# Order of work around the stage changes of a two-block transformer kernel: product 4 ahead of 3, tail tile and closing sums later, residual stores on GpSimd's queue

## Chip, cores and metric

One NeuronCore of a Trainium2 chip runs the whole program. The metric is the device time of one execution in microseconds (us). Smaller is better.

## What is computed

x is 8 sequences x 256 tokens x 1024. Two blocks follow each other, each with a residual:

```python
gate = x @ W_gate.T + lora(x; A_gate, B_gate, adapter of the sequence)   # 2752 wide
up   = x @ W_up.T   + lora(...)
act  = silu(gate) * up
x1   = x + act @ W_down.T + lora(act; A_down, B_down)
logits = x1 @ Wr.T + 5 * onehot(language)          # 8 experts, top 2, softmax
out  = x1 + x1 @ W.T + 2 * einsum(h(x1; A), gates, B)
```

Everything is float32. Biases and norms do not occur.

## The kernel before

**Halves and stages.** The tokens go in two halves of 1024 (two chunks of 512). Each half runs three stages: GATE (22 pairs of weight tiles, for gate and up), DOWN (12 pairs in three groups of four; a pair makes two 128-row tiles of the residual) and OUT (5 pairs; pair 0 holds routing and the experts' A). 2752 is 21 full tiles and a tail of 64 rows; the tail of gate and up share one tile, pair 0 of GATE.

**Seven products.** A pair is a 2x2 block product done with seven block products in place of eight (Winograd's form). "P3.7" is product 7 of pair 3. Products 5, 6, 7 and 3 use sums of weight blocks; the activations have seven sums or blocks too ("variants", one region of `xv` for each product number). For float32 accuracy each operand is split into a high and a low part and each product has three passes of matmuls (`wv_hi*xv_hi`, `wv_hi*xv_lo`, `wv_lo*xv_hi`): 12 matmuls of 128x512, or 9 in the last group of DOWN, whose depth is three tiles.

**Who does what.** TensorE (PE) multiplies. ScalarE (ACT) rounds: `wv_hi<-stage` or `<-sums`, `xv_hi<-...`, and `keep` copies a finished bank to `xb` (all through one copy helper, L986). VectorE (DVE) makes the low parts (`rest`, L1317), adds banks onto results (`add`, L1320), makes weight and activation sums (`less`, L1323) and products (`times`, L1326). GpSimd (POOL) only issues DMAs, apart from routing's small tile. SyncE (SP) issues the loads. Every queue runs in order, and each engine waits on semaphores.

**What sets the order.** `schedule` and `down_schedule` write out the order of products and low-rank terms (ORDER); every engine walks through the same list. A product's number in its stage is its step. At each step ACT and DVE work four steps ahead (`ahead`, four slots of `wv`):

```python
def ahead(half, n):          # DVE
    if n + WRING < STEPS:
...
        split_step(half, st, n + WRING - BEFORE[st])   # low part of the weights, then weight sums
    if n - 1 in V_AT:
        split_v(half, *V_AT[n - 1])                    # low part of a variant's piece
```

ACT rounds at step n what is to be split. V_STEPS tells at which steps of DOWN the pieces of each variant, loaded back from DRAM (`act_dram`), are rounded (ACT at the step, DVE one step later). At step n DVE first adds product n's bank to the residual (`evict`, so it waits for the end of product n), then does `ahead`.

**Around the stage changes.** `act_tail` (ACT, four instructions) and `tail_product` (DVE, a multiplication and a memset) finish the tail tile. `make_t` makes four activation sums of each pair of tiles; POOL stores them (`store_variant`). `round_ad` and `split_ad` prepare the adapters' A for `ldown_part` ("L0", "L1", "L2": 32, 32 and 24 matmuls), which waits for `ad_ready` and for variants 1, 5, 2 and 3 of its group. `up_term` ("B8.21") adds the low-rank part in the last group, and its eviction follows it. `store_x1` stores the residual x1 to `out`; x_sum 5 and x_sum 4 of OUT, which overwrite x1, wait for those stores. PREPARE says at which step of OUT and GATE the sums of variants 6, 7, 4 and 3 are made (`prepare`: DVE sums, ACT rounds, DVE splits). P0.7 of a stage needs `keep` of P0.6, which stands on ACT behind the rounding of those variants.

**Banks.** Product 4 accumulates onto 7's bank, 7 onto 6's and 6 onto 1's, 3 onto 5's; P10.1 uses the bank of P8.4, and waits until that is evicted.

## Time and profile before

| | |
|---|---|
| median of 3 runs | 1673.24 us (1673.14 to 1674.75) |
| the profiled execution, and its span | 1675.52 us, 1673.8 us |
| busy: PE, PE weight load, DVE, ACT, POOL | 96%, 78%, 70%, 40%, 8% |
| mean granted TensorE clock | 0.984 |
| stage starts, first half: DOWN, OUT | 478.5, 724.8 us |
| stage starts, second half: GATE, DOWN, OUT | 843.5, 1303.7, 1551.9 us |

PE is all but full, so what counts is where it stands still and where its clock is not the full one. A clock of 1.00 is 2.4 GHz, one of 0.50 is 1.2 GHz. The busy time of PE includes the matmuls at either clock.

### The profile page before, as it was taken

What the parts mean: (1) busy time and instruction counts of PE and PEld (TensorE: products, weight loads), DVE (VectorE), ACT (ScalarE), POOL (GpSimd) and SP (SyncE); (2) the same over time, 40 slices, a digit from 0 to 9 for tenths busy, and PEclk for the clock granted to TensorE, in tenths of its full rate; (3) what the DMA queues carried; (4) which work ended last, traced back from release to release, by engine and by line L of the source; (5) the groups of instructions that cost most, each with busy time, mean ns of one, the idle gap of its engine ahead of it and who ended that gap; (6) DMA issues with size and microseconds to landing.
All of it is one profiled execution on the core that took longest, in us unless ns stands there. A gap on an engine that the chain in (4) does not pass through costs nothing.

```text
span 1673.8 us, 19725 instructions
## 1 busy us (share of the span) xinstructions
PE 1600.2 (96%) x6904; PEld 1305.7 (78%) x6904; DVE 1167.7 (70%) x1810; ACT 665.8 (40%) x1094; POOL 135.8 (8%) x218
## 2 busy tenths in 40 slices
PE   6999999999989999989998999999999899999899
PEld 4778888888877878768777788888888688787687
DVE  7666666666686868787596666666666968687864
ACT  5533333333352424344355333333334524252432
POOL 4001000000110000000200001000110100000011
PEclk9999999999999999999999999999999999999999
DMA  5225233333464534223722343333335644433154
GB/s 193 69 101 207 105 107 120 115 105 104 157 241 137 177 93 147 89 88 129 159 63 97 104 166 107 108 104 104 110 111 190 231 142 139 118 113 123 56 139 74
DMA packets 99779, 210.98 MB, mean 126 GB/s; under 512 B 9794, under 2 KB 42818, under 8 KB 99682
## 3 DMA queue, kind: packets, MB, share of 16 engines
q1 hardware_dynamic: 79104, 147.48, 26.8%
q0 software_dynamic: 18272, 53.86, 10.5%
q10 hardware_dynamic: 2306, 8.39, 1.3%
q8 instruction: 56, 0.92, 0.2%
q14 instruction: 41, 0.34, 0.1%
HBM read 152.54 MB, written 60.03 MB: 127 GB/s over the span
## 4 chain that ended last, share of the span: by engine, by line
PE 73%; DVE 11%; issue 7%; DMA 4%; ACT 3%; SPq 1%; ACTq 0%; DVEq 0%; POOL 0%; POOLq 0%
PE chain L884 29%; PE cd L884 11%; PE bc L884 11%; PE chain L836 9%; PE bc L836 4%; PE cd L836 3%; DMA stage<-w_down 3%; DVE xv_lo L1317 3%; PE ex L854 2%; DVE wv_lo L1317 2%; DVE xr L1323 1%; DVE xr L1320 1%; ACT wv_hi L986 1%; DVE sums L1323 1%; PE bc L898 1%
## 5 line engine op out<-in xcount | busy, mean ns | idle before, releaser
L1317 DVE TENSOR_TENSOR wv_lo<-stage,wv_hi 128x512 fp32r<-128x512 f32 (+1 forms) x312 | 210.7, 676 | 267.0 <-ACT wv_hi L986 266.3
L884 PE MATMUL chain<-xv_hi,wv_hi 128*128 128x512 f32 x864 | 344.6, 399 | 39.1 <-ACT xb L986 26.3
L884 PE MATMUL chain<-xv_lo,wv_hi 128*128 128x512 f32 x864 | 341.1, 395 | 0.0
L884 PE MATMUL chain<-xv_hi,wv_lo 128*128 128x512 f32 x864 | 340.6, 394 | 0.0
L986 ACT ACTIVATE wv_hi<-stage 128x512 fp32r<-128x512 f32 (+1 forms) x312 | 192.2, 618 | 357.2 <-PE cd L884 95.7
L1317 DVE TENSOR_TENSOR wv_lo<-sums,wv_hi 128x512 fp32r<-128x512 f32 (+1 forms) x234 | 158.4, 677 | 138.4 <-ACT wv_hi L986 138.3
L986 ACT ACTIVATE wv_hi<-sums 128x512 fp32r<-128x512 f32 (+1 forms) x234 | 144.3, 618 | 250.0 <-PE chain L836 91.3
L884 PEld LDWEIGHTS chain<-xv_hi,wv_hi 128*128 128x128 f32 x864 | 165.5, 192 | 79.3 <-ACT xb L986 29.2
L986 ACT ACTIVATE xb<-chain 128x512 f32<-128x512 f32 x171 | 101.7, 595 | 244.6 <-PE chain L884 132.7
L884 PEld LDWEIGHTS chain<-xv_hi,wv_lo 128*128 128x128 f32 x864 | 164.9, 191 | 35.5
L884 PEld LDWEIGHTS chain<-xv_lo,wv_hi 128*128 128x128 f32 x864 | 165.8, 192 | 34.2
L836 PE MATMUL chain<-xv_hi,wv_hi 128*128 128x512 f32 x352 | 140.3, 399 | 12.9 <-DVE xr L1320 6.2
L836 PE MATMUL chain<-xv_lo,wv_hi 128*128 128x512 f32 x352 | 139.1, 395 | 0.0
L836 PE MATMUL chain<-xv_hi,wv_lo 128*128 128x512 f32 x352 | 138.6, 394 | 0.0
L884 PE MATMUL bc<-xv_hi,wv_hi 128*128 128x512 f32 x312 | 124.7, 400 | 11.5 <-DVE xb L1320 10.6
L884 PE MATMUL cd<-xv_hi,wv_hi 128*128 128x512 f32 x320 | 125.3, 391 | 1.1 <-DVE xr L1320 1.1
L884 PE MATMUL cd<-xv_lo,wv_hi 128*128 128x512 f32 x320 | 124.8, 390 | 0.0
L884 PE MATMUL cd<-xv_hi,wv_lo 128*128 128x512 f32 x320 | 124.7, 390 | 0.0
L884 PE MATMUL bc<-xv_lo,wv_hi 128*128 128x512 f32 x312 | 123.6, 396 | 0.0
L884 PE MATMUL bc<-xv_hi,wv_lo 128*128 128x512 f32 x312 | 123.3, 395 | 0.0
L1317 DVE TENSOR_TENSOR xv_lo<-xv_lo,xv_hi 128x1024 fp32r<-128x1024 f32 (+1 forms) x70 | 92.8, 1325 | 0.0
L836 PEld LDWEIGHTS chain<-xv_hi,wv_hi 128*128 128x128 f32 x352 | 67.1, 191 | 31.8 <-DVE xr L1320 8.7
(149 smaller groups left out, 2453.2 us busy)
## 6 DMA issues: line engine op xcount, KB each, us to landing
stage<-w_gu SPq DMA_DIRECT2D x86, 512.0 KB, 4.6
xv_lo<-act_dram SPq DMA_DIRECT2D x28, 1024.0 KB, 5.9
act_dram<-xr POOLq DMA_DIRECT2D x92, 256.0 KB, 2.3
stage<-w_down SPq DMA_DIRECT2D x16, 1024.0 KB, 6.0
act_dram<-xb POOLq DMA_DIRECT2D x62, 256.0 KB, 2.3
xv_lo<-act_dram SPq DMA_DIRECT2D x14, 768.0 KB, 4.7
xb<-lb_dram SPq DMA_DIRECT2D x132, 64.0 KB, 4.4
xr<-x_t SPq DMA_DIRECT2D x32, 256.0 KB, 6.0
```

What stands on the lines that cost most here:

```text
L836: mm = nc.tensor.matmul(bank_of(DOWN, p, j), wv[w][:, n % WRING, k * P:(k + 1) * P], x_operand(j, a, k), start=opens and k == 0 and (w, a) ...
L854: mm = nc.tensor.matmul(ex[:, 0, :], ad_tile(k, j), x_operand(j, a, k), start=(j, k, a) == (1, 0, HI), stop=(j, k, a) == (3, steps - 1, LO))
L884: mm = nc.tensor.matmul(out_bank, wv[w][:, n % WRING, k * P:(k + 1) * P], x_operand(j, a, k), start=opens and first, stop=last, skip_group ...
L898: nc.tensor.matmul(bank, lbw[0:96, f * 2 * P + c * P:f * 2 * P + (c + 1) * P], ranks[0:96, 2 * c + f, :], start=False, stop=True, skip_gro ...
L986: return nc.scalar.activation(dst, src, ACT.Copy, **kw)
L1317: return nc.vector.tensor_tensor(dst, whole, high.bitcast(F32), ALU.subtract)
L1320: return nc.vector.tensor_tensor(dst, one, other, ALU.add)
L1323: return nc.vector.tensor_tensor(dst, one, other, ALU.subtract)
```

## The change

No arithmetic is added or taken away. The order of DOWN's products changes (within each two pairs 1 and 2 of one pair follow each other, 4 comes ahead of 3, L0 comes six products earlier, and in the last group 3 is last); pieces of variants, sums, tail tile, closing terms of the experts and the x1 stores move to other steps or queues.

```diff
-        at += products((2, 6), (2, 3), (2, 7)) + [("EXPERT", 2, 0)] + products((2, 4)) + [("EXPERT", 2, 1)]
+        at += products((2, 6), (2, 3)) + [("EXPERT", 2, 0)] + products((2, 7)) + [("EXPERT", 2, 1)] + products((2, 4))
...
-            if g < LAST_GROUP:
-                at += both(1, 2, 5, 6, 3, 7, 4) + ([("L", g, 0)] if duo == 0 else [])
+            if g == 0 and duo == 0:
+                at += head(1, 2) + both(5, 6) + [("L", g, 0)] + both(7, 4, 3)
+            elif g + 1 < LAST_GROUP:
+                at += head(1, 2) + both(5, 6, 7, 4, 3)
+            elif g < LAST_GROUP and duo == 0:
+                at += head(1, 2) + both(5, 6, 7, 4, 3) + [("L", g, 0)]
+            elif g < LAST_GROUP:
+                at += head(1, 2) + both(5, 6, 3, 7, 4)
             elif duo == 0:
-                at += both(1, 5) + [("L", g, 0)] + both(6, 3, 7) + ups(22, 12) + both(2) + ups(11) + both(4) + ups(21)
+                at += head(1, 5) + [("L", g, 0)] + both(6, 2) + each(7, 22) + ups(11) + each(4, 21) + each(3, 12)
             else:
-                at += both(1, 5, 6) + each(3, 12) + each(7, 22) + each(2, 11) + each(4, 21)
+                at += head(1, 5) + both(6) + each(2, 11) + each(7, 22) + each(4, 21) + each(3, 12)
...
-V_STEPS = ({1: (-6, -5), 2: (-4, -3), 5: (-1, 0), 6: (1, 2), 3: (3, 4), 7: (5, 6), 4: (7, 8)},
+V_STEPS = ({1: (-7, -6), 2: (-5, -4), 5: (-1, 0), 6: (1, 2), 3: (3, 4), 7: (5, 6), 4: (7, 8)},
...
-PREPARE = ({(0, 2): 6, (1, 2): 7, (1, 5): 4, (1, 6): 3}, {}, {(0, 5): 6, (0, 2): 7, (1, 2): 4, (0, 6): 3})
+PREPARE = ({(0, 2): 6, (1, 2): 7, (1, 5): 4, (1, 6): 3}, {}, {(1, 1): 6, (1, 5): 7, (1, 2): 4, (1, 6): 3})
```

On POOL the x1 stores of tiles 0 to 3 come behind its last loads of x_t, those of 4 to 7 behind routing's tile:

```diff
+                for h in range(KH):
+                    store_x1(half, h)
...
+                for h in range(KH, KT):
+                    store_x1(half, h)
```

On SP, at the start of DOWN, a_down's four loads now stand ahead of the loads of variants 7 and 4:

```diff
-                load_v(half, 0, 5)
                 load_w(half, 1)
-                for j in (6, 3, 7, 4):
+                for j in (5, 6, 3):
...
+                load_v(half, 0, 7)
+                load_v(half, 0, 4)
```

On ACT (the x1 stores go, at step 71 of DOWN and at P0.1 of OUT; so does `act_tail` at the tail's terms):

```diff
-                        if (p, j) == (1, 3):
+                        if (p, j) == (3, 6):
+                            act_tail(half)
+                        if (p, j) == (2, 1):
                             round_ranks(half)
...
-                        if at == 15:
-                            for h in range(KH):
-                                store_x1(half, h)
...
+                        if at in (26, 27):
+                            round_x(half, OUT, 2, 2 * (at - 26))
+                            round_x(half, OUT, 2, 2 * (at - 26) + 1)
...
                             if j == 7:
                                 round_w(half + 1, GATE, *first[1])
+                                round_xs(half + 1, GATE, 5)
```

On DVE:

```diff
+                        if (p, j) == (1, 3):
+                            split_ranks(half)
                         if (p, j) == (2, 2):
-                            split_ranks(half)
...
-                        elif (p, j) == (3, 2):
+                        elif (p, j) == (3, 7):
...
-                        if at == 0:
+                        if at in (6, 17, 46):
+                            split_ad(half, (6, 17, 46).index(at))
+                        if at == 7:
                             act1(half, PAIRS[GATE] - 1)
-                        if at < 4:
-                            make_t(half, FT // 2 - 1, (5, 7, 6, 4)[at])
+                            for j in (5, 7, 6, 4):
+                                make_t(half, FT // 2 - 1, j)
...
-                        if (p, j) == (2, 3):
+                        if (p, j) == (2, 6):
                             split_h(half)
```

Line numbers of the change are a few higher: `rest`, `add`, `less` and `times` are L1326, L1329, L1332 and L1335 there. What the order puts where is shown at three places, all on DVE.

GATE of the first half, around the end of pair 2's products. `xr<-xr,ex` adds the tail's terms, `xb<-xb,bc` are take_c and take_b of pair 2, `xr<-xr 64x1024` and the memset are `tail_product`. Before:

```order
L1320 TENSOR_TENSOR xr<-xr,ex 128x512
L1317 TENSOR_TENSOR wv_lo<-sums,wv_hi 128x512 [waits w_hi]
L1323 TENSOR_TENSOR stage<-stage 128x512 [waits stage_in2]
L1317 TENSOR_TENSOR wv_lo<-stage,wv_hi 128x512 [waits w_hi]
L1326 TENSOR_TENSOR xr<-xr 64x1024 [waits tail_silu]
L1505 MEMSET xr 64x1024
L1320 TENSOR_TENSOR xb<-xb,bc 128x512 [waits p1_read,lora_done]
L1320 TENSOR_TENSOR xb<-xb,bc 128x512 [waits u3_read,lora_done]
```

The same place in the change:

```order
L1329 TENSOR_TENSOR xr<-xr,ex 128x512
L1326 TENSOR_TENSOR wv_lo<-sums,wv_hi 128x512 [waits w_hi]
L1332 TENSOR_TENSOR stage<-stage 128x512 [waits stage_in2]
L1326 TENSOR_TENSOR wv_lo<-stage,wv_hi 128x512 [waits w_hi]
L1329 TENSOR_TENSOR xb<-xb,bc 128x512 [waits p1_read,lora_done]
L1329 TENSOR_TENSOR xb<-xb,bc 128x512 [waits u3_read,lora_done]
```

The tail's two instructions have left the place ahead of take_c and take_b; they now stand behind P3.7's step, 16 instructions later.

DOWN, step 6 (P0.6) of the first group in the change. `xr<-xr,chain` is the eviction of P0.6; `ranks<-xb,ranks` is `split_ad`, for which L0 waits, and L0 stands on PE behind step 7:

```order
L1329 TENSOR_TENSOR xr<-xr,chain 128x512 [waits acc_in0,product_done]
L1326 TENSOR_TENSOR wv_lo<-stage,wv_hi 128x512 [waits w_hi]
L1332 TENSOR_TENSOR sums<-stage,sums 128x512 [waits stage_in0]
L1326 TENSOR_TENSOR xv_lo<-xv_lo,xv_hi 128x1024 [waits down_v_hi]
L1726 MEMSET xb 128x512
L1326 TENSOR_TENSOR ranks<-xb,ranks 128x4x32 [waits ad_hi]
L1326 TENSOR_TENSOR ranks<-xb,ranks 128x4x32 x4
```

Before, `split_ad` stood at step 4 and L0 behind step 13:

```order
L1320 TENSOR_TENSOR xr<-xr,bc 128x512 [waits acc_in1,product_done]
L1317 TENSOR_TENSOR wv_lo<-sums,wv_hi 128x512 [waits w_hi]
L1323 TENSOR_TENSOR stage<-stage 128x4x128 [waits stage_in0]
L1317 TENSOR_TENSOR xv_lo<-xv_lo,xv_hi 128x1024 [waits down_v_hi]
L1317 TENSOR_TENSOR ranks<-xb,ranks 128x4x32 [waits ad_hi]
L1317 TENSOR_TENSOR ranks<-xb,ranks 128x4x32 x4
```

The distance from the adapters' split to the product that needs it falls from nine steps to one.

DOWN, steps 8 and 9 in the change: eviction, weights and a piece of variant 4, twice. The second piece is the last that P0.4, now step 10, waits for:

```order
L1329 TENSOR_TENSOR xr<-xr,chain 128x512 [waits evicted,product_done]
L1326 TENSOR_TENSOR wv_lo<-sums,wv_hi 128x512 [waits w_hi]
L1326 TENSOR_TENSOR xv_lo<-xv_lo,xv_hi 128x1024 [waits down_v_hi]
L1329 TENSOR_TENSOR xr<-xr,chain 128x512 [waits evicted,product_done]
L1326 TENSOR_TENSOR wv_lo<-sums,wv_hi 128x512 [waits w_hi]
L1326 TENSOR_TENSOR xv_lo<-xv_lo,xv_hi 128x1024 [waits down_v_hi]
L1329 TENSOR_TENSOR xr<-xr,chain 128x512 [waits acc_in1,product_done]
```

Before, the same pieces stood at the same steps (8 and 9), and P0.4 was step 12.

## Rows read from the trace of the kernel before

**Rows 1.** Waits of PE, whole run: us in total, times, longest us

```profile
PE chain L884 <- ACT xb L986: 26.3, 7, 6.3
PE bc L884 <- DVE xb L1320: 10.6, 3, 4.1
PE chain L836 <- DVE xr L1320: 6.2, 5, 2.6
PE chain L836 <- DVE xv_lo L1317: 5.8, 4, 1.9
PE bc L836 <- DVE xv_lo L1317: 4.0, 4, 1.8
```

**Rows 2.** Timeline of DVE, tail: start us, us, instruction, idle before

```profile
92.30 1.21 DVE L1326 TENSOR_TENSOR xr<-xr 64x1024 f32<-64x1024 f32 x1
93.76 0.91 DVE L1505 MEMSET xr<- 64x1024 f32 x1 [0.25 <-issue]
```

**Rows 3.** The chain that ended last, GATE: start us, us, piece

```profile
96.04 5.49 PE bc L884 x12
...
110.04 2.74 PE bc L884 x12
```

**Rows 4.** Timeline of PE, P3.1's first matmul

```profile
78.86 0.50 PE L884 MATMUL chain<-xv_hi,wv_hi 128*128 128x512 f32 x1 [1.25 <-DVE xb L1326]
```

**Rows 5.** Timeline of ACT, PE and DVE where GATE becomes DOWN

```profile
471.80 0.63 ACT L986 ACTIVATE wv_hi<-stage 128x512 fp32r<-128x512 f32 x1 [3.10 <-DMA stage<-w_down]
...
473.91 0.79 PE L884 MATMUL chain<-xv_hi,wv_hi 128*128 128x512 f32 x1 [2.45 <-ACT xb L986]
...
481.06 0.68 DVE L1326 TENSOR_TENSOR xb<-xb,chain 128x512 f32<-128x512 f32 x1
```

**Rows 6.** Stretches: busy us of each engine, PE's clock, DMA share, GB/s

```profile
471.00:479.00 8.00, 5.55 (x19) 4.08 (x18) 6.05 (x8) 3.54 (x6) 0.54 (x1) 0.79 1.04 411
100.00:450.00 350.00, 350.00 (x1534) 288.65 (x1533) 224.39 (x350) 130.85 (x227) 36.25 (x66) 1.00 0.35 120
```

**Rows 7.** Timeline of DVE, first steps of DOWN

```profile
487.32 0.68 DVE L1320 TENSOR_TENSOR xr<-xr,chain 128x512 f32<-128x512 f32 x1
487.92 0.68 DVE L1317 TENSOR_TENSOR wv_lo<-sums,wv_hi 128x512 fp32r<-128x512 f32 x1
...
489.12 1.22 DVE L1317 TENSOR_TENSOR xv_lo<-xv_lo,xv_hi 128x1024 fp32r<-128x1024 f32 x1
490.26 0.68 DVE L1323 TENSOR_TENSOR xr<-xr,xb 128x512 f32<-128x512 f32 x1
...
500.88 1.10 DVE L1317 TENSOR_TENSOR ranks<-xb,ranks 128x128 fp32r<-128x128 f32 x5
```

**Rows 8.** Timeline of DVE and PE, last group of DOWN

```profile
676.73 1.75 DVE L1317 TENSOR_TENSOR xv_lo<-xv_lo,xv_hi 128x1536 fp32r<-128x1536 f32 x1
...
692.05 0.72 PE L836 MATMUL chain<-xv_hi,wv_hi 128*128 128x512 f32 x1 [2.60 <-DVE xr L1320]
```

**Rows 9.** DMA issues by tensor: KB each, median us to landing

```profile
out<-xb POOLq DMA_DIRECT2D x28, 256.0 KB, 5.3
stage<-w_down SPq DMA_DIRECT2D x8, 768.0 KB, 4.6
```

**Rows 10.** Timeline of DVE, ACT and PE, start of OUT

```profile
738.00 2.36 DVE L1323 TENSOR_TENSOR xr<-xr 128x1024 f32<-128x1024 f32 x2
...
751.11 2.13 ACT L986 ACTIVATE xv_hi<-xr 128x1024 fp32r<-128x1024 f32 x2 [2.63 <-DVE xr L1323]
...
753.78 0.80 PE L884 MATMUL chain<-xv_hi,wv_hi 128*128 128x512 f32 x1 [6.26 <-ACT xb L986]
```

**Rows 11.** Timeline of DVE and ACT, experts' terms in OUT

```profile
788.53 1.29 DVE L1317 TENSOR_TENSOR ranks<-xr,ranks 128x512 fp32r<-128x512 f32 x2
...
803.08 0.60 ACT L986 ACTIVATE xb<-chain 128x512 f32<-128x512 f32 x1 [7.00 <-DMA out<-xb]
```

**Rows 12.** Timeline of PE, GATE of the second half, P0.7

```profile
869.94 0.79 PE L884 MATMUL chain<-xv_hi,wv_hi 128*128 128x512 f32 x1 [2.62 <-ACT xb L986]
```

More of the change, by code:

```diff
@@ L567, in store_variant, with store_x1 @@
                 pool.dma_start(act_dram[half, i, REGION[j]], variant(j, i)).then_inc(stored[j], 16)
+            def store_x1(half, h):
+                for c in range(CHUNKS):
+                    pool.wait_ge(evicted, x1_no(half, h, c))
+                pool.dma_start(out[half, h], xr[:, h, :]).then_inc(x1_stored[h], 16)
             def store_out(half, q, f, c):
@@ L703, in _ @@
                         sp.wait_ge(rank_split, 2 * (half + 1))
+                        sp.wait_ge(tail_done, half + 1)
                         for k in range(KH + 1):
@@ L737, in _ @@
                     load_w(half, DUO_PAIRS * g + 5)
-                    load_v(half, g + 1, 3)
-                    load_v(half, g + 1, 7)
-                    load_v(half, g + 1, 4)
+                    for j in (7, 4, 3) if g + 1 < LAST_GROUP else (3, 7, 4):
+                        load_v(half, g + 1, j)
                 load_w(half, DUO_PAIRS * LAST_GROUP + 2)
@@ L1181, in minus_ldown @@
                 copy(ranks[0:96, 3, :], ranks[0:96, 2, :].bitcast(F32), scale=-1.0).then_inc(ldown_minus, 1)
-            def store_x1(half, h):
-                for c in range(CHUNKS):
-                    sc.wait_ge(evicted, x1_no(half, h, c))
-                sc.dma_start(out[half, h], xr[:, h, :]).then_inc(x1_stored[h], 16)
             sc.dma_start(adapters[:, :], adapter_of).then_inc(adapters_in, 16)
@@ L1223, in _ @@
                         round_lb(half, 2)
-                        act_tail(half)
                     elif j == 22 and p:
@@ L1241, in _ @@
                             round_b_down(half, at // 2 - 25)
[L1242 to L1243 removed]
+                        if at in (4, 16, 45):
+                            round_ad(half, (4, 16, 45).index(at))
                         at -= BEGIN_LAST
@@ L1264, in _ @@
                         ahead(half, BEFORE[OUT] + STEP[OUT][(p, j)])
-                        if (p, j) == (0, 1):
-                            for h in range(KH, KT):
-                                store_x1(half, h)
-                        if (p, j) in ((0, 1), (1, 1)):
-                            round_x(half, OUT, 2, 2 * p)
-                            round_x(half, OUT, 2, 2 * p + 1)
                         if (p, j) in PREPARE[OUT]:
@@ L1310, in _ @@
                             order_ranks(half + 1)
-                            round_xs(half + 1, GATE, 5)
         @block.vector
@@ L1502, in tail_product @@
             def tail_product(half):
-                dve.wait_ge(tail_silu, CHUNKS * (half + 1))
-                times(xr[0:TAIL, 6, :], xr[0:TAIL, 6, :], xr[0:TAIL, 7, :])
-                nc.vector.memset(xr[TAIL:2 * TAIL, 6, :], 0.0).then_inc(tail_done, 1)
+                times(xr[0:TAIL, 6, :], xr[0:TAIL, 6, :], xr[0:TAIL, 4, :]).then_inc(tail_done, 1)
             def make_t(half, i, j):
@@ L1688, in _ @@
                             make_t(half, 0, 5)
-                        elif (p, j) == (3, 2):
+                        elif (p, j) == (3, 7):
+                            dve.wait_ge(tail_silu, CHUNKS * (half + 1))
+                            nc.vector.memset(xr[TAIL:2 * TAIL, 6, :], 0.0)
                             tail_product(half)
@@ L1728, in _ @@
                             split_ldown(half)
-                        if at in (18, 19):
-                            split_x(half, OUT, 1, 2 * (at - 18))
-                            split_x(half, OUT, 1, 2 * (at - 18) + 1)
-                        if at in (20, 21):
-                            x_sum(half, OUT, 5, at - 20)
-                        if at in (22, 23):
-                            split_x(half, OUT, 5, at - 22)
+                        if at in (17, 18):
+                            split_x(half, OUT, 1, 2 * (at - 17))
+                            split_x(half, OUT, 1, 2 * (at - 17) + 1)
+                        if at in (19, 20):
+                            x_sum(half, OUT, 5, at - 19)
+                        if at in (21, 22):
+                            split_x(half, OUT, 5, at - 21)
+                        if at == 27:
+                            split_x(half, OUT, 2, 0)
+                            split_x(half, OUT, 2, 1)
                     elif kind == "L":
@@ L1745, in _ @@
                         ahead(half, BEFORE[OUT] + STEP[OUT][(p, j)])
-                        if (p, j) in ((1, 1), (0, 5)):
-                            split_x(half, OUT, 2, 0 if p else 2)
-                            split_x(half, OUT, 2, 1 if p else 3)
+                        if (p, j) == (0, 1):
+                            split_x(half, OUT, 2, 2)
+                            split_x(half, OUT, 2, 3)
                         if (p, j) in PREPARE[OUT]:
@@ L1767, in _ @@
                                 split_w(half + 1, GATE, *first[2])
+                                split_xs(half + 1, GATE, 5)
                     elif kind == "LOGITS":
@@ L1793, in _ @@
                             weight_sum(half + 1, GATE, p, j)
-                    split_xs(half + 1, GATE, 5)
 _OUT = (HALVES, KT, P, NT)
```

39 lines of the change are left out of this document (19 added, 20 removed).

## The prediction

> **What bounds the kernel now.** I read the table of busy times first: PE is busy 96% of the span, and at the pace of a product (12 matmuls in 2.74 us [rows 3]) there is little to win outside its stops. The second view is the list of PE's waits [rows 1]: 26.3 us behind ACT's copies of banks, 10.6 us behind DVE's additions to `xb`, 6.2, 5.8 and 4.0 us in DOWN. The third is the chain that ended last around each wait, then the timelines. The reader is to see there that a wait costs twice: P3.5 in GATE starts after a wait of 4.1 us and then takes 5.49 us in place of 2.74 [rows 1, 3], because the granted clock has fallen to the lower level (1.2 GHz). The short wait of 2.45 us at P21.4 did it as well: clock 0.79 over 8 us, 0.21 x 8 x 2 = 3.4 us at half rate, 1.7 us lost [rows 5, 6]. So I price a wait at its length, plus 1.7 us from about 2.4 us on and plus 2.7 us from about 4 us on. Between 100 and 450 us PE never waits, and DVE is busy 224 of 350 us, ACT 131 [rows 6]: there is room there.
>
> **Tail tile.** DVE's order is take_c and take_b behind the tail's product (1.21 us) and memset (0.91 us), which themselves wait for four ACT instructions [rows 2]. P3.5 waits for that take_b: 4.1 + 2.75 us. The change puts all of it behind P3.6 and P3.7, where the 36% of DVE and 63% of ACT that are free cover 2.1 and 2.6 us. If that cover failed, P4.5 would be late next, by at most those 2.6 us. Both halves have the same wait (two of the three of the 10.6 us [rows 1]): 2 x 6.9 = 13.8 us gained. `split_ranks` one step earlier takes 1.2 us out of the wait of P3.1 (1.25 us [rows 4]), or of the one ahead of it, once a half: 2.4 us.
>
> **GATE to DOWN.** Now P21.4 waits 2.45 us because ACT stands 3.10 us in front of its copy, waiting for pair 1's weights [rows 5]. The new order needs those weights one step later, behind the copy, so wait and clock go. After it DVE is late: pieces of variants cost 0.21 + 1.36 + 1.80 us ([rows 1] hold them for both halves), 0.4 us at P1.1, and some 0.15 us of restart at each. Sum: 2.45 + 1.7 + 3.8 + 0.7 = 8.7 us a half, all removable.
>
> But two waits take their place. First L0. On DVE, an addition or a low part of weights takes 0.60 us from start to start, a piece 1.14 us, `split_ad` 1.1 us [rows 7]. From the end of act0 to the end of `split_ad` stand seven steps of (0.60 + 0.60 + 1.14), five weight sums of 0.60, 1.2 us of memsets and 1.1 us: 21.7 us. PE has eight products of 2.72 us, 21.8 us, in front of L0. Before, act0 ended at 481.7, 3.3 us after DOWN's first product (478.5) [rows 5]. In the change PE comes 4.0 us earlier (wait and clock gone), DVE, which loses only its wait for ACT and gets one piece more, some 2.2 us: act0 ends 5.1 us after P0.1 starts. L0 is then 5.1 - 0.1 = 5.0 us late, of which 0.8 us is already taken as short waits at P0.5 and P0.6: 4.3 us at L0, and 2.7 us of clock. Lower bound: even a DVE with nothing queued begins step 6 with P0.6's end and needs 0.60 x 3 + 1.14 + 0.5 + 1.1 = 4.5 us, against the 2.72 of P1.6: 1.9 us. Second, P0.4 is now step 10, and its last piece is split in step 9, behind the eviction of P1.7, that is behind the end of the product just ahead of it: 0.2 + 0.60 + 0.60 + 1.22 + 0.15 = 2.8 us that nothing covers, plus 1.7 us if the clock falls. L0's 7.25 us let DVE catch up, so no third wait follows. Sum after: 0.1 + 0.9 + 4.5 + 2.7 + 2.8 + 1.7 = 12.7 us against 8.7. I take -4 us a half, -8 us together; ends: +4 us a half (1.9 us at L0 without a fall of the clock, 2.8 us at P0.4 without one) and -6 us.
>
> **Middle of DOWN.** P4.4 waits for a piece of variant 4 that ACT rounds late since it waits for the next weights (up to 1.9 us [rows 1]). With 4 ahead of 3 and the pieces three to four steps ahead of their product, this goes: 2.0 + 1.5 us over the halves.
>
> **Last group.** P10.1 waits 2.60 us for P8.4's eviction [rows 8] and runs at the lower clock (1.7 us, in the second half 3.2 us). With P8.3 and P9.3 behind P8.4 and P9.4 some 4 us of matmuls cover it. New: B8.22 comes one product earlier, while DVE has the piece of variant 4 (1.75 us [rows 8]) ahead of the split that B8.22 needs: 1.5 us; and DVE's sum for pair 10 now stands one step behind the release of the slot into which that pair's weights are loaded (4.6 us to landing [rows 9]), in front of the eviction that P9.4 needs: about 1.8 us. The same pattern at pair 8 costs 0.3 us a half, as much as the 0.25 us of P9.1 that goes. 4.3 + 5.8 - 2 x 3.3 = 3.5 us gained, between 0 and 8.
>
> **Start of OUT.** P0.7 waits 6.26 us for ACT's copy of P0.6, which stands behind the rounding of variant 4 (2.13 us) [rows 10]; that waits for DVE, which makes 6, 7 and 4 in turn, 2.36 us of sums and 2.36 us of low parts each. DVE begins with variant 6 at 738.00, 13.2 us after OUT's first product (724.8). In the change one of its two pairs of variant 2's pieces is done before OUT (1.3 us), ACT is free of four store issues (2.9 us) and of the piece that delayed it, and 6 is due at P1.1 in place of P0.5: by the same row lengths DVE begins at 8.0 us. From there 3 x 4.7 us of variants and five steps' weights and sums of 0.60 lead to a copy of P0.6 at 25.0 us after the start, against 28.9 now: 3.9 us less a half, wait still 3.2 us, clock as before. 7.8 us gained, between 3 and 14.
>
> **Experts and second GATE.** EXPERT 0 comes a product earlier, so the store of the first output, for which ACT waits 7.00 us [rows 11] and with it P3.5 2.4 us, starts 2.7 us earlier. But the low parts it needs (1.29 us [rows 11]) stand behind P2.6's step: 1.3 us of new wait in each half, while only the first half has the old one (the third of the 10.6 us): +2.6 - 2 x 1.3 = 0. In GATE of the second half P0.7 waits 2.62 us [rows 12] plus 1.7 us of clock at the end of a DVE queue without gaps; the two pieces of variant 5 (2.36 us, as [rows 10] for the same size) move into gaps at the end of OUT: 0.5 us is left, 3.8 us gained.
>
> **x1 stores on POOL.** POOL has nothing else there; x_sum 4 needs the last four about 21 us into OUT, and they are issued 3 to 5 us into it. POOL's stores of 256 KB land after 5.3 us [rows 9], so 10 us or more are spare: nothing. The Trainium skill (SBUF — State Buffer, the box on the "DVE blocks DMA" trap) says that a DMA from GpSimd's queue has its descriptors written by GpSimd, which a VectorE instruction in a two-port mode locks out, and advises the ACT or SP queue; this speaks against the move. The rows of POOL's stores beside a busy DVE bear out no such delay. By the rule the stores would come late by some DVE instructions, which the spare time holds; only much more would count, which is the slow rival below.
>
> **Sum.** 13.8 + 2.4 - 8 + 3.5 + 3.5 + 7.8 + 0 + 3.8 = 26.8 us. The profiled execution took 1675.5 us, 2.3 us over the median of 1673.24, so 1648.7 us in its terms and 1646.4 us as a median. I forecast 1646 us.
>
> **Rivals.**
> (a) The new waits at L0 and P0.4 don't come, or without the clock: DVE is less late than I reckon. For it: the sum of DVE's queue and of PE's products are equal within 0.1 us, so L0's wait hangs on the 5.1 us alone. Then 2 x 8 us come on top at most of this: 1630 us.
> (b) OUT's start gains nothing, since the chain of sums and low parts on DVE is as long as before and what was moved ahead delays the last group; DOWN's new waits come in full (-12 us). 26.8 - 7.8 - 4 = 15: 1658 us.
> (c) Slower: the x1 stores on POOL. x_sum 4 and, through ACT's copy, P0.7 wait one for one once the stores land more than about 15 us after issue (spare time plus wait). To eat 26.8 us they would have to land after 15 + 13.4 = 28 us in both halves; at 30 us: 1646 + 30 = 1676 us. Against it: 5.3 us [rows 9].
> (d) Waits move one product on and the clock falls at other places: no change, 1673 us.
>
> **How the numbers follow.** Forecast 0.50, (a) 0.20, (b) 0.22, (c) 0.04, (d) 0.04. A measurement of this kernel tells 0.2%, 3.3 us, from no change. The range 1630 to 1660 us takes in (a) and (b) and leaves about 0.15 out. Faster: all but (c) and (d), 0.93; same 0.03; slower 0.04.
>
> **What would show it.** In the waits: no 4.1 us at P3.5, no ACT wait in front of P21.4; a wait of PE `ex` L873 for `ranks` (L0), 3 to 5 us, twice, and one of 2.6 us at P0.4 for `xv_lo`; at P0.7 of OUT 3 us in place of 6.3. I am wrong if L0 starts without a wait, if `out<-xr` on POOL takes over 15 us to land, or if waits turn up between 100 and 120 us, behind the tail.

## The result, and the profile after

The changed kernel takes 1654.66 us (median of 4 runs, 1650.13 to 1658.35) against 1673.19 us of the kernel before on the same chip. The ratio is 0.989, with a 95% interval of 0.986 to 0.991, so it is faster by 18.5 us, 1.1%. I had forecast 1646 us. The profiled execution took 1655.33 us with a span of 1653.7 us. One execution of experiment e8 fell into a slow state (1979.36 us, mean granted clock 0.753) and is left out of its times; all other times in this document are of fast runs.

The first view is again the list of PE's waits over the whole run (columns: us in total, times, longest us); it answers to [rows 1].

```profile
PE chain L903 <- ACT xb L1005: 13.5, 5, 4.1
PE chain L903 <- DVE xv_lo L1326: 8.3, 2, 7.2
PE ex L873 <- DVE ranks L1326: 8.1, 2, 4.0
PE chain L855 <- DVE xr L1329: 7.2, 6, 1.7
PE chain L855 <- DVE xv_lo L1326: 5.3, 2, 2.7
PE chain L903 <- DVE wv_lo L1326: 2.8, 1, 2.8
PE chain L888 <- DVE ranks L1326: 2.7, 2, 1.4
PE ex L968 <- issue: 2.3, 2, 1.1
```

ACT's copies of banks hold PE up for 13.5 us in place of 26.3, and the 10.6 us behind DVE's additions to `xb` are gone. The two longest of the new waits are the first low-rank product (line `ex` L873, 4.0 us twice) and P0.4 (`chain` L855 behind `xv_lo`, 2.7 us twice). The shorter ones (P10.4 and P9.4 in the last group, B8.22 in line L888, the experts' term in line L968) come further below.

A list of waits leaves out what the clock costs after them. So I read the two timelines of PE in another way as well: a matmul takes 0.2267 us from start to start at full pace (12 in 2.72 us), and what a stretch takes beyond its matmuls at that pace is what waits and clock cost in it together. This is an ordinary table worked out from the two timelines, in us. A stretch runs from the start of its first product (P0.1, P2.1, P5.1 and P20.5 in GATE, P0.1, P2.1 and P8.1 in DOWN, P0.1 and P2.1 in OUT) to the start of the next stretch's:

```
stretch                             half 0         half 1        gained   my term
                                before  after  before  after      both
ahead of the first product         6.6    7.2                    -0.6       0
GATE, pairs 0 and 1               16.3   16.6     4.5    4.7      -0.5       3.8
GATE, pairs 2 to 4, all terms     10.7    2.4    10.3    2.4      16.3      16.2
GATE, the pairs between            1.7    1.7     1.7    1.7       0         0
GATE, last two pairs               4.4    0.7     4.1    0.6       7.1  }   -8
DOWN, pairs 0 and 1, with L0       4.9   11.9     5.1   11.9     -13.8  }
DOWN, pairs 2 to 7                 2.1    0.6     2.6    0.9       3.2       3.5
DOWN, last group                   5.4    6.1     6.7    7.6      -1.6       3.5
OUT, pairs 0 and 1                 7.7    3.8     8.3    2.7       9.5       7.8
OUT, experts and the rest          3.1    1.5     2.9    4.1       0.4       0
```

Both kernels do the same matmuls, so these gains are the whole difference (20.2 us between the profiled executions). Two rows stand out against their terms: the last group of DOWN and the first pairs of GATE.

**The tail.** The chain that ended last, in the stretch that answers to [rows 3] (start us, us, piece):

```profile
91.49 2.74 PE bc L903 x12
94.23 8.16 PE chain L903 x36
```

P3.5 starts at 91.49 without a wait and takes 2.74 us, not 5.49.

**The start of DOWN.** PE at L0 and P0.4, and DVE in front of each (timelines), which answer to [rows 7]:

```profile
493.67 0.79 PE L873 MATMUL ex<-xv_hi,ranks 128*128 128x512 f32 x1 [4.04 <-DVE ranks L1326]
...
511.93 0.47 PE L855 MATMUL chain<-xv_hi,wv_hi 128*128 128x512 f32 x1 [2.67 <-DVE xv_lo L1326]
```

```profile
492.59 1.03 DVE L1326 TENSOR_TENSOR ranks<-xb,ranks 128x128 fp32r<-128x128 f32 x5
...
509.30 0.69 DVE L1329 TENSOR_TENSOR xr<-xr,chain 128x512 f32<-128x512 f32 x1 [0.23 <-PE chain L855]
509.96 0.69 DVE L1326 TENSOR_TENSOR wv_lo<-sums,wv_hi 128x512 fp32r<-128x512 f32 x1
510.57 1.22 DVE L1326 TENSOR_TENSOR xv_lo<-xv_lo,xv_hi 128x1024 fp32r<-128x1024 f32 x1
```

L0 starts as `split_ad` (492.59) is done. P0.4 starts behind three DVE instructions in a row, the first of which had to wait for the end of P1.7. Stretches of the same time (us, busy us of PE, PEld, DVE, ACT and POOL, PE's clock, DMA share, GB/s):

```profile
467.00:486.00 19.00, 18.96 (x84) 15.39 (x83) 17.73 (x28) 13.12 (x21) 0.54 (x1) 1.00 0.75 287
486.00:494.00 8.00, 3.96 (x17) 2.98 (x17) 7.94 (x15) 3.16 (x4) 0.00 (x0) 0.90 0.00 1
494.00:502.00 8.00, 8.00 (x25) 6.33 (x25) 5.74 (x9) 0.00 (x0) 3.20 (x6) 0.67 0.28 102
```

DVE is busy 17.73 of 19 and 7.94 of 8 us ahead of L0, and in the 8 us behind the wait the granted clock is 0.67 of full speed: 0.33 x 8 = 2.6 us of work lost, in a stretch in which nothing waits.

**The last group of DOWN.** P10.4 has a wait that I did not foresee, in both halves:

```profile
709.96 0.50 PE L855 MATMUL chain<-xv_hi,wv_hi 128*128 128x512 f32 x1 [1.71 <-DVE xr L1329]
```

```profile
703.22 1.22 DVE L1332 TENSOR_TENSOR xr<-xr 128x1024 f32<-128x1024 f32 x1
...
705.89 1.22 DVE L1326 TENSOR_TENSOR xv_lo<-xr,xv_hi 128x1024 fp32r<-128x1024 f32 x1
707.03 0.68 DVE L1329 TENSOR_TENSOR xr<-xr,cd 128x512 f32<-128x512 f32 x1
707.63 0.55 DVE L1326 TENSOR_TENSOR wv_lo<-sums,wv_hi 128x384 fp32r<-128x384 f32 x1
708.10 1.22 DVE L1326 TENSOR_TENSOR xv_lo<-xr,xv_hi 128x1024 fp32r<-128x1024 f32 x1
709.23 0.68 DVE L1329 TENSOR_TENSOR xr<-xr,chain 128x512 f32<-128x512 f32 x1
```

The reader is to see that DVE has no gap here. P10.7 and its low-rank term are through when P11.7 starts, at 705.80. The addition that empties the bank for P10.4 starts only at 709.23, behind the sums and splits made ahead for OUT.

**The starts of OUT and of the second gate stage.** PE at P0.7 of each, which answer to [rows 10] and [rows 12]:

```profile
744.77 0.64 PE L903 MATMUL chain<-xv_hi,wv_hi 128*128 128x512 f32 x1 [3.06 <-ACT xb L1005]
...
859.51 0.50 PE L903 MATMUL chain<-xv_hi,wv_hi 128*128 128x512 f32 x1 [2.62 <-ACT xb L1005]
```

In OUT the wait halved (6.26 before). In the second gate stage it is the same to the hundredth, though the split of variant 5 was moved. DVE there (timeline; GATE's first product starts at 834.84):

```profile
833.80 2.35 DVE L1326 TENSOR_TENSOR xv_lo<-xr,xv_hi 128x1024 fp32r<-128x1024 f32 x2
...
839.04 0.69 DVE L1326 TENSOR_TENSOR wv_lo<-sums,wv_hi 128x512 fp32r<-128x512 f32 x1 [1.09 <-ACT wv_hi L1005]
...
841.27 0.69 DVE L1326 TENSOR_TENSOR wv_lo<-sums,wv_hi 128x512 fp32r<-128x512 f32 x1 [0.94 <-ACT wv_hi L1005]
...
842.49 2.35 DVE L1332 TENSOR_TENSOR xr<-xr 128x1024 f32<-128x1024 f32 x2
```

Now DVE stands idle for 1.09 and 0.94 us, then starts variant 6 at 842.49, 7.65 us after P0.1. The time that variant 5 no longer takes has become idle time. In the kernel before, P0.1 of this stage and variant 6 stand at these times:

```profile
845.27 0.50 PE L884 MATMUL chain<-xv_hi,wv_hi 128*128 128x512 f32 x1 [0.69 <-ACT xb L986]
...
852.92 2.35 DVE L1323 TENSOR_TENSOR xr<-xr 128x1024 f32<-128x1024 f32 x2
```

That is 7.65 us as well: the chain that sets P0.7 has not moved against PE at all. (The stage starts of the second half in the section on the kernel before are a little early; in its trace they are 845.3, 1304.7 and 1552.9 us.)

### The profile page after: what moved, and what is told of

It is laid out like the page before. It is cut to its first block, busy times and chain, and to the rows that moved or that the text cites. A ratio compares the mean times of both kernels' runs of the same rounds, so it can differ in the third digit from the quotient of the medians.

```text
span 1653.7 us, 19727 instructions
## 1 busy us (share of the span) xinstructions
PE 1596.6 (97%) x6904; PEld 1305.4 (79%) x6904; DVE 1167.4 (71%) x1810; ACT 666.5 (40%) x1094; POOL 143.9 (9%) x234
## 3 DMA queue, kind: packets, MB, share of 16 engines
q0 software_dynamic: 20576, 62.25, 11.9%
## 4 chain that ended last, share of the span: by engine, by line
PE 80%; DVE 12%; issue 3%; ACT 2%; DMA 2%; SPq 1%; DVEq 0%; ACTq 0%
PE chain L903 32%; PE cd L903 12%; PE bc L903 11%; PE chain L855 11%; PE bc L855 4%; PE cd L855 4%; DVE xv_lo L1326 3%; PE ex L873 3%; DVE wv_lo L1326 2%; DVE xr L1332 2%; DVE xr L1329 1%; DMA stage<-w_down 1%; PE bc L917 1%; DVE xb L1329 1%; PE cd L917 1%
## 5 line engine op out<-in xcount | busy, mean ns | idle before, releaser
L903 PE MATMUL chain<-xv_hi,wv_hi 128*128 128x512 f32 x864 | 342.8, 397 | 26.6 <-ACT xb L1005 13.5
L1326 DVE TENSOR_TENSOR wv_lo<-stage,wv_hi 128x512 fp32r<-128x512 f32 (+1 forms) x312 | 210.0, 675 | 224.1 <-ACT wv_hi L1005 223.8
L1326 DVE TENSOR_TENSOR wv_lo<-sums,wv_hi 128x512 fp32r<-128x512 f32 (+1 forms) x234 | 158.3, 676 | 137.6 <-ACT wv_hi L1005 137.5
L903 PEld LDWEIGHTS chain<-xv_hi,wv_hi 128*128 128x128 f32 x864 | 164.6, 191 | 66.8 <-ACT xb L1005 17.5
L855 PE MATMUL chain<-xv_hi,wv_hi 128*128 128x512 f32 x352 | 140.0, 398 | 12.7 <-DVE xr L1329 7.2
L855 PE MATMUL chain<-xv_hi,wv_lo 128*128 128x512 f32 x352 | 139.1, 395 | 0.0
L855 PE MATMUL chain<-xv_lo,wv_hi 128*128 128x512 f32 x352 | 139.0, 395 | 0.0
L1329 DVE TENSOR_TENSOR xr<-xr,chain 128x512 f32<-128x512 f32 x96 | 65.5, 682 | 39.5 <-PE chain L855 39.0
L1326 DVE TENSOR_TENSOR xv_lo<-xv_lo,xv_hi 128x1024 fp32r<-128x1024 f32 (+1 forms) x70 | 92.6, 1323 | 0.0
```

The source lines that it names most:

```text
L855: mm = nc.tensor.matmul(bank_of(DOWN, p, j), wv[w][:, n % WRING, k * P:(k + 1) * P], x_operand(j, a, k), start=opens and k == 0 and (w, a) ...
L903: mm = nc.tensor.matmul(out_bank, wv[w][:, n % WRING, k * P:(k + 1) * P], x_operand(j, a, k), start=opens and first, stop=last, skip_group ...
L1326: return nc.vector.tensor_tensor(dst, whole, high.bitcast(F32), ALU.subtract)
L1329: return nc.vector.tensor_tensor(dst, one, other, ALU.add)
```

## The experiments

Each edit is shown against the changed kernel or an earlier experiment. Every time is a median with its lowest and highest run; the kernel before gave 1673.5 to 1673.8 us beside them.

**One part alone: the tail (e4).** The kernel before, with this part of the change and no other (with it go the second part of the tail into tile 4 and the loads of the residual behind it):

```
+   if (p, j) == (3, 6): act_tail(half)          # ACT, was at TAIL
+   elif (p, j) == (3, 7): wait; memset; tail_product(half)   # DVE, was (3, 2)
```

> The kernel before, with only the work on the tail tile moved as in the change (silu at step P3.6, clearing and product at P3.7, the second half of it kept in tile 4, the loads of residual tiles behind it). Theory: P3.5's wait and the slow clock after it go in both halves, 13.8 us of the 20: 1673.2 - 13.8 = 1659.4 us. Rival: only the waits themselves go (2 x 4.1 = 8.3 us) and the clock falls elsewhere: 1665 us.

Measured: 1659.72 us (1655.96 to 1663.02), 13.8 us less; ratio 0.992 (0.989 to 0.995). P3.5 starts without a wait. The runs spread over 7 us, so the second digit is luck, but the rival's 1665 us lies outside all four. This part alone is about three quarters of what the change gained.

**P0.4's wait: variants one step earlier (e1).**

```
- 5: (-1, 0), 6: (1, 2), 3: (3, 4), 7: (5, 6), 4: (7, 8)
+ 5: (-2, -1), 6: (0, 1), 3: (2, 3), 7: (4, 5), 4: (6, 7)
```

> The changed kernel, with the pieces of variants 5, 6, 3, 7 and 4 of the first group rounded and split one product step earlier. Theory: P0.4's wait of 2.67 us in the changed kernel is one of order. The last piece of variant 4 stands on DVE behind the eviction of P1.7, so it can't begin before P1.7 ends, and 0.6 + 0.69 + 1.22 us of DVE work follow. One step earlier it stands behind P0.7's eviction: both waits and the slow clock after them go, 2 x (2.67 + 1.70) = 8.7 us, 1646 us against 1654.7; the wait of the first low-rank product (4.04 us) stays, as DVE has the same number of pieces ahead of it. Rival: DVE is simply full in the first steps of DOWN, so the wait moves to the low-rank product or to P0.7 and the time stays at 1654 to 1655.

Measured: 1646.52 us (1645.98 to 1648.19); ratio 0.984 (0.982 to 0.986). The wait for `xv_lo` at L855 has left the list, while L0's is there, a little longer (5.0 us in place of 4.0):

```profile
PE ex L873 <- DVE ranks L1326: 10.0, 2, 5.0
```

DVE was not too full for P0.4. Its last piece stood one step too late. What L0 waits for comes a little later by it.

**L0 back where it was (e2).**

```
- head(1, 2) + both(5, 6) + [("L", g, 0)] + both(7, 4, 3)
+ head(1, 2) + both(5, 6, 7, 4, 3) + [("L", g, 0)]
```

> The changed kernel with the first low-rank product of DOWN (L0) behind the 14th product, as in the kernel before, and nothing else. Simple reading of the table of waits: its wait of 4.04 us and the 2.74 us of slow clock after it go in both halves, 13.6 us, 1641 us. Theory: L0's 7.3 us of matmuls stand now between P1.6 and P0.7, and DVE has the second piece of variant 7 ready only at 496.56, 6.9 us after P1.6's end at 489.6. Without L0 in between, P0.7 waits some 6.9 us in L0's place, P0.4 still waits 2.7, and as much clock is lost: 1655 to 1662 us, no gain or a loss. The price of what the change did here is DVE's work ahead of variant 7, not the place of L0.

Measured: 1659.58 us (1657.14 to 1660.56); ratio 0.992 (0.990 to 0.994), no faster than the changed kernel, as the theory had it. PE at P0.7 and P0.4:

```profile
495.43 0.77 PE L855 MATMUL chain<-xv_hi,wv_hi 128*128 128x512 f32 x1 [7.10 <-DVE xv_lo L1326]
...
506.35 0.47 PE L855 MATMUL chain<-xv_hi,wv_hi 128*128 128x512 f32 x1 [2.67 <-DVE xv_lo L1326]
```

Whoever takes L0's wait of 4.0 us off the list by moving L0 gets one of 7.1 us at P0.7. L0's position alone was not the fault.

**L0 back, and DVE in the order in which PE needs things (e3).** The edit of e2, and (the memset that stood with `split_ad` at step 6 moves with it):

```
- 3: (3, 4), 7: (5, 6), 4: (7, 8)          + 7: (3, 4), 4: (5, 6), 3: (7, 8)
- split_ad at 6, act1 and make_t at 7      + split_ad at 9, act1 and make_t at 10
```

> The changed kernel with L0 behind the 14th product, and DVE and ACT in the order in which PE now needs things: variants 7 and 4 ahead of 3 in the first group, the split of the adapters at step 9 in place of 6, the last product of the gate stage and its variants at step 10 in place of 7. Theory (DVE's order against PE's is what costs 11.15 us a half at the start of DOWN): P0.7 finds variant 7 split (some 489 us against its turn at 489.6), P0.4 too, both waits go: 1654.7 - 22.3 = 1632 us, and 1636 if waits of 1 to 2 us are left. Rival (DVE is full there, whatever the order): the wait goes to another product, 1650 to 1655 us.

Measured: 1633.91 us (1632.03 to 1635.28); ratio 0.976 (0.974 to 0.978). The first two pairs of DOWN cost 1.3 us a half in place of 11.9, and one short wait is left there:

```profile
488.33 0.50 PE L855 MATMUL chain<-xv_hi,wv_hi 128*128 128x512 f32 x1 [0.21 <-DVE xr L1329]
```

So 21 us of what the change paid here came from DVE's order of work, which didn't follow PE's new one: it still made variant 3 ahead of 7 and 4, and the adapters' split and the gate's last product ahead of things that PE needed sooner. The edit changes L0's place and both parts of DVE's order at once. How the 21 us divide between the two parts, and what they would give with L0 in its new place, no run shows. The next experiments stand on this version.

**The stores of x1 on ACT's queue again (e5).**

```
- POOL: store_x1(half, h) for h in range(KT)
+ ACT: the first four at BEGIN_LAST + 15, the last four at (0, 1) of OUT
```

> The version of experiment e3 (1633.9 us) with the 16 stores of x1 issued by ACT again, as in the kernel before, at the same two places. Each group of four takes ACT 2.9 us to issue. Theory: this ACT time is mostly covered. The second group fell on ACT's start of OUT, where it is now idle for 1.3 + 1.6 + 2.6 us in waits, and the chain that sets P0.7 runs on DVE: 0 to 1 us a half more, 1634 to 1636 us. So the queue that the stores are on explains nearly none of what the start of OUT gained. Rival: ACT's issue time is on the path to the copy of P0.6 and P0.7's wait grows by 2.9 us a half to 6 us: 1640 us or more with the slow clock.

Measured: 1635.46 us (1634.41 to 1636.35); ratio 0.977 (0.975 to 0.979), against 1633.91. P0.7 of OUT waits 3.51 us in place of 3.06, P10.4 2.19 in place of 1.71. The queue is worth about 1.5 us, hardly more than the measurement tells, as the runs of the two versions overlap. From issue to landing (DMA issues: KB each, median us) the stores took, in the changed kernel and in this one:

```profile
out<-xr POOLq DMA_DIRECT2D x16, 512.0 KB, 3.7
```

```profile
out<-xr ACTq DMA_DIRECT2D x16, 512.0 KB, 4.4
```

They were not slower on GpSimd's queue. Nor is the queue itself shown to be faster: the first store of a group lands after 2.9 to 3.0 us from GpSimd and after 2.7 us from ACT, and the later ones take longer on both. ACT issues four in a row, of which the last lands after 4.8 to 6.5 us; GpSimd issues them in twos. By the Trainium skill (SBUF — State Buffer, the box on the "DVE blocks DMA" trap) a VectorE instruction in a two-port mode would hold up the descriptors of such stores; nothing of the kind shows in these numbers, with DVE at work all around them. DVE's work there is additions, subtractions and products of two tensors (TENSOR_TENSOR) nearly throughout; whether any of it runs in such a mode no run here shows, so this doesn't test the trap.

**Variant 5 of the second gate stage late again (e6).** Its rounding and its split go back to the end of OUT, as in the kernel before.

> The version of e3 with the rounding and the split of variant 5 for the second gate stage put back to the very end of OUT, as in the kernel before. My prediction's term: 3.8 us worse, 1637.7 us. Theory from the trace of the changed kernel: the term is nought, since P0.7's wait of 2.62 us stayed as it was when variant 5 was moved; the chain of variants 6, 7 and 4 on DVE starts with the step of P0.2, whenever variant 5 is done. 1633.9 +- 1 us and P0.7's wait of 2.6 us unchanged.

Measured: 1631.98 us (1631.59 to 1632.42); ratio 0.975 (0.974 to 0.977), and P0.7 waits 2.62 us as ever:

```profile
848.74 0.50 PE L903 MATMUL chain<-xv_hi,wv_hi 128*128 128x512 f32 x1 [2.62 <-ACT xb L1005]
```

The early variant 5 is worth nothing: the first two pairs of the second gate stage cost 3.0 us in this profile and in that of e3. This version is even 1.9 us below e3, but its profile gains that elsewhere, where the edit changes nothing: 1.2 us in the last group of DOWN, where P9.4 waits 1.47 and 1.50 us in place of 2.08 twice, and 1.0 us at the start of OUT, where P0.7 waits as long as in e3 and less is lost to the clock after it.

**P10.4's wait: products 7 ahead of products 2 (e7).** P10.4 is then the fourth product behind P10.7, as in the kernel before, in place of the second; three products stand between them in place of one.

```
- head(1, 5) + both(6) + each(2, 11) + each(7, 22) + each(4, 21) + each(3, 12)
+ head(1, 5) + both(6) + each(7, 22) + each(2, 11) + each(4, 21) + each(3, 12)
```

> The version of e3 with products 7 of the last two pairs of DOWN ahead of their products 2, so that four products stand between P10.7 and P10.4, in place of two. Theory: P10.4's wait of 1.71 us is for the eviction of P10.7 from the same bank, which DVE, full with the sums and splits for OUT, reaches late. With four products in between it goes, with some 0.3 us of restart: 2 x 2.0 = 4 us, 1630 us. Rival: DVE's backlog stays and another product (P11.4, P10.3 or OUT's P0.1) waits in its place: 1634 us.

Measured: 1625.72 us (1623.13 to 1632.82); ratio 0.973 (0.970 to 0.975). P10.4 has no wait, and no other product of the last two pairs has one. The gain looked like twice the price of the wait, so I ran it again (e12) beside e11:

> The version of e7 a second time, beside e11 on one chip, since its four executions lay between 1623 and 1633 us. Theory: two waits of 1.71 us and their restarts are all that its edit took away, so the median is 1628 to 1630 us, 4 to 6 us under e3's 1633.9, and what it was below that came from the clock and from transfers at the start. Rival: it is worth 8 us, 1625 to 1626 us again.

Measured: 1627.39 us (1626.26 to 1629.20); ratio 0.972 (0.971 to 0.974). That is 6.5 us under e3, between the two expectations. In the profiles of e3 and of this run the last group costs 6.6 and 6.6 us against 4.9 and 4.0, 4.3 us together. The other 2.2 us stand at the start of OUT. P0.7 waits 3.06 us there in both profiles and both halves, but 2.9 us were lost to the clock after it in each half of e3 and 1.8 us in each half of this run. In the other profiles the same wait was followed by 0.1 to 3.0 us of loss, whatever the edit, so these 2.2 us may be chance; no run shows that they belong to it.

**The second gate stage: variants 6, 7, 4 and 3 started earlier (e8).**

```
- (0, 2): 6, (1, 2): 7, (1, 5): 4, (1, 6): 3     # both halves
+ (0, 1): 6, (0, 2): 7, (1, 1): 4, (1, 2): 3     # second half alone
```

> The version of e3 in which, in the second gate stage alone, ACT and DVE begin the variants 6, 7, 4 and 3 one or two product steps earlier, at P0.1, P0.2, P1.1 and P1.2 in place of P0.2, P1.2, P1.5 and P1.6. Theory: P0.7's wait (2.62 us) and what the clock costs after it (1.3 us) come from where this chain of work starts, some 2.7 us too late: both go, 3.9 us, 1630 us. This is the step that the prediction priced at 3.8 us and put down to variant 5. Rival: DVE's weights for the next products fall behind the chain and P0.5 or P0.6 waits instead, no gain, 1633 to 1635 us.

Measured: 1633.14 us (three runs, 1631.57 to 1635.66); ratio 0.976 (0.974 to 0.978), against 1633.91 of e3. The rival held, though at another product. P0.7's wait is gone, and P1.6 has it:

```profile
845.95 0.77 PE L904 MATMUL chain<-xv_hi,wv_hi 128*128 128x512 f32 x1 [2.95 <-DVE wv_lo L1327]
```

With one step each, on the version of e7 (e11):

```
+ (0, 1): 6, (1, 1): 7, (0, 5): 4, (0, 6): 3     # second half alone
```

> The version of e7, in which the variants of the second gate stage are prepared just one product step earlier each (6 at P0.1, 7 at P1.1, 4 at P0.5, 3 at P0.6). In the trace of the changed kernel DVE stands idle for 1.09 and 0.94 us at its steps P1.1 and P0.2 in front of this chain and is full from there to P0.7. Theory: these 2.0 us are what can be had; e8 failed because it put 7, 4 and 3 ahead of the weights of P1.6. P0.7's wait falls from 2.62 to some 0.6 us and the clock doesn't fall: 3 us, 1622.7 us against the 1625.7 of e7, or 3 us below the repeat of e7 on the same chip. Rival: any start earlier than now makes weights late: a wait of P0.6 or P1.6 for a low part of weights of 2 us or more, no gain.

Measured: 1627.27 us (1625.40 to 1627.54), ratio 0.972 (0.970 to 0.973), against 1627.39 of e7 on the same chip. The wait went from 2.62 to 1.50 us:

```profile
844.88 0.50 PE L904 MATMUL chain<-xv_hi,wv_hi 128*128 128x512 f32 x1 [1.50 <-ACT xb L1006]
```

That is the 0.94 us of idle time that stood in front of the chain at P0.2's step. The other gap, 0.97 us at the first of these two steps, is still there. 1.1 us is under what the runs can tell. Of the 3 us that I expected, one shows in the profile and 0.1 in the medians.

**ACT's copy of P0.6 ahead of the rounding of variant 4 (e9)**, in GATE and OUT, on the version of e7:

```
- ACT rounds 4 at (1, 5) in GATE, (1, 2) in OUT, 3 at (1, 6)
+ ACT rounds 4 at (0, 6), behind the copy, and 3 at (0, 7)
```

> The version of e7 (1625.7 us), in which ACT alone rounds variants 4 and 3 later, in both stages and both halves: 4 behind its copy of P0.6 in place of ahead of it, 3 behind its copy of P0.7. DVE's order stays. Theory: P0.7's wait (3.07 us in OUT twice, 2.62 in the second gate stage, 2.8 to 5.7 in the first) is one of ACT's order: the copy of P0.6 has all it needs at the end of P0.6 and stands behind a rounding that waits for DVE. The waits go, with the clock's 1.0 to 1.7 us each; short waits of 0.4 to 0.8 us may come at P1.7 and P0.4. 2 x (3.07 + 1.2) + 2.62 + 0.5 + 3 - 2 = 12.7 us, 1613 us, between 1610 and 1617. Rival, on which the prediction's reckoning rests (a chain on DVE that has to run through before P0.7, so that only what makes DVE's work shorter or earlier helps): P0.7 or P0.4 waits as long for DVE's split, 1625 us.

Measured: 1629.74 us (1628.19 to 1632.32); ratio 0.973 (0.972 to 0.975). I had expected 1613. The waits at P0.7 did go, those behind ACT's copies are 2.8 us in all, in place of 12.3 in the profile of e7 and 15.2 in that of e12. But in OUT PE now stops at the routing's transposes, for as long:

```profile
PE ex L947 <- DVE xb L1330: 6.5, 2, 3.3
...
745.71 0.46 PE L947 MATMUL ex<-ident,xr 8*128 8x8 f32 x3 [3.34 <-DVE xb L1330]
```

Behind that stand a wait of DVE for ACT, one of ACT for a transfer, and its issue by SP:

```profile
737.45 0.69 DVE L1327 TENSOR_TENSOR wv_lo<-sums,wv_hi 128x512 fp32r<-128x512 f32 x1
...
738.16 0.80 SPq L652 DMA_DIRECT2D stage<-w_out  x2
...
741.80 0.63 ACT L1006 ACTIVATE wv_hi<-stage 128x512 fp32r<-128x512 f32 x1 [5.24 <-DMA stage<-w_out]
742.47 0.69 DVE L1327 TENSOR_TENSOR wv_lo<-stage,wv_hi 128x512 fp32r<-128x512 f32 x1 [2.55 <-ACT wv_hi L1006]
```

The weights of pair 2 are loaded into the slot of pair 0. SP issues the load at 738.16, when DVE has split pair 0's last weights (737.45 + 0.69), and DVE does that behind the whole chain of variants. So the rival was right in substance: by this trace DVE's chain bounds this start, through the slot as well as through the copy. The second gate stage shows the same, a wait of ACT of 5.24 us for `stage<-w_gu` and waits of PE of 0.96 and 1.79 us.

**Both terms 22 behind both products 7 (e10)**, in the first two pairs of the last group, on the version of e9:

```
- both(6, 2) + each(7, 22) + ups(11)
+ both(6, 2, 7) + ups(22, 11)
```

> The version of e9 with both low-rank terms 22 of the first two pairs of the last group behind both products 7 (P8.7, P9.7, B8.22, B9.22) in place of one behind each. Theory: B8.22's wait of 1.36 us is for a split that DVE reaches late; a product of 2.06 us in front of it covers it. The eviction of P8.7 then comes later, with 0.7 us of terms between it and P8.4: up to 0.3 us of wait there. P9.4's wait (1.5 us) has its own cause, DVE's sum of weights for pair 10, and stays. 2 x (1.36 - 0.3) = 2.1 us less than e9. Rival: P8.4 or P9.4 waits for what B8.22 waited for, and nothing is gained.

Measured: 1637.85 us (1636.50 to 1639.68); ratio 0.978 (0.976 to 0.980), 8.1 us slower than e9. B8.22's wait is gone, and P8.4 waits 5.8 us:

```profile
666.90 0.80 PE L856 MATMUL chain<-xv_hi,wv_hi 128*128 128x512 f32 x1 [5.79 <-DVE xr L1330]
```

```profile
665.69 0.56 DVE L1330 TENSOR_TENSOR sums<-stage 128x384 f32<-128x384 f32 x1 [3.98 <-DMA stage<-w_down]
666.16 1.28 DVE L1330 TENSOR_TENSOR xr<-xr,chain 128x512 f32<-128x512 f32 x2
```

The addition that frees P8.4's bank comes with its low-rank term, and that now stands behind P9.7's step on DVE, which sums the weights of pair 10. DVE stood 3.98 us in front of that sum, waiting for the transfer. I had put this sum into P9.4's wait and left it out of P8.4's.

## Why the prediction was right or wrong

The time was in the range and the sign was right. The size was 8 us too good (1646 against 1654.7). Between the profiled executions the gain was 20.2 us where the sum said 26.8.

- **Tail tile and ranks.** Priced at 13.8 + 2.4 = 16.2 us; the stretch gave 16.3. The part alone gave 13.8 us (e4). The room between 100 and 450 us held it: PE has no wait there after the change either.
- **GATE to DOWN.** Priced at 8.7 us gained and 12.7 spent in each half, a loss of 8 us over both. Measured over both halves: 13.8 us lost in DOWN and 7.1 gained in GATE, a loss of 6.6. Each new wait was near its price: L0 4.04 us for 4.3, P0.4 2.67 for 2.8, the clock as reckoned. Rival (a), that the waits don't come, is out. For P0.4 the prediction named DVE's order as the cause; for L0 it added up the whole of DVE's queue. That another order of the same work takes both waits away was not in it; e1 shows it for P0.4 and e3 for both.
- **Middle of DOWN.** 3.2 us for 3.5.
- **Last group: wrong.** P10.1's wait went as said, and B8.22 (1.36 us for 1.5) and P9.4 (1.58 and 1.51 for 1.8) came as said. The failed step is the sum that ended in "3.5 us gained": it left out P10.4, which now has only P11.7 between itself and P10.7 and waits 1.71 us for P10.7's eviction in both halves, 1.9 us with the restart, and in the second half 1.7 us more by the clock. With 1.6 us lost in place of 3.5 gained, the sum was 5.1 us too high here. It took in what DVE does for the first two pairs and not what it does for the last two, where it also prepares OUT. e7 takes the wait away.
- **Start of OUT.** Priced at 7.8 us, measured 9.5. The mechanism held: variant 6 starts 8.0 us and P0.7 25.0 us after OUT's first product, both as said, and P0.7's wait was to be 3.2 us and is 3.06. The extra 1.7 us is luck. The same wait was followed by 1.7 us lost to the clock in the first half and by some 0.5 us in the second. e5 shows that the queue of the stores has little part in the gain, and e9 that DVE's chain bounds what is left. What the earlier pieces of variant 2 and the later step of variant 6 are worth each, no run separates.
- **Experts.** A new wait of 1.3 us, measured 1.14 and 1.15.
- **Second gate stage: wrong.** The failed step is "the two pieces of variant 5 ... move into gaps at the end of OUT: 0.5 us is left, 3.8 us gained". It took the start of DVE's chain to be the end of what stood ahead of it. The chain starts behind DVE's step of P0.2, in which it splits weights that ACT rounds only when P0.2 has ended. In the kernel before DVE reached that split at 851.71, just as ACT had rounded (851.04 + 0.63 us), so both limits stood at the same place, and the saved time became two gaps of 1.09 and 0.94 us. The term was nought (e6). The other way to use it, an earlier start (e8, e11), gave 1.1 us at most. With 0.2 us lost here and 0.3 in the same pairs of the first half, this row was 4.3 us too high.
- **x1 stores on POOL.** No loss, as said: they landed after 3.7 us (median; the last after 5.0 us at most); rival (c) is out. Of the rivals, (b) named a time nearer to the result, 1658 us, but by what did not happen: OUT gained more than its term.

The two misses are 9.4 us together. That the forecast was only 8 us off is in part luck: OUT gained 1.7 us more than priced, the start of DOWN lost 1.4 us less. The rest (1.7 us between the profiled gain and the medians) is within the 8 us by which the changed kernel's own runs differ. The gain of 7.1 us at the end of GATE was read from the profiles and not tested by itself.

## What to carry to other kernels

When products change their order on the engine that is never to wait, write down for each operand the new deadline, and put the engines that make the operands into that order too; here that was worth another 21 us, more than the whole change gained. Before pricing work moved earlier as a gain, find what starts the chain behind it: if that is another engine's step, the time turns into idle time. A wait on the list is not what its removal is worth: behind P0.7's wait stood an equally late one for a transfer, and moving L0 or B8.22 turned 4.0 into 7.1 and 1.4 into 5.8 us, each time since an in-order engine had something else in front.

The versions of e7 and e11 are the best found, and the runs don't tell them apart: 1627.3 us side by side, 2.8% under the kernel before and 1.7% under the changed one (0.972 / 0.989).
